# Attention and mixture-of-experts block on eight cores: order and queues of the first loads, and the place of the chosen-weight store on the sync queue

**Profile.** One profiled execution on the slowest core, in us unless ns is written; L12 is line 12 of the kernel. 1 busy time (PEld: TensorE's weight loads), 2 busy tenths in 40 slices (PEclk: granted clock), 3 DMA queues, 4 the chain that ended last, 5 costly groups with the idle time before them and its releaser, 6 DMA issues.

```text
span 160.4 us, 3727 instructions; the slowest of 8 cores (156.3 to 160.4 us)
## 1 busy us (share of the span) xinstructions
PE 145.4 (91%) x973; PEld 91.6 (57%) x973; DVE 115.7 (72%) x271; ACT 94.9 (59%) x166; POOL 103.1 (64%) x106
## 2 busy tenths in 40 slices
PE   5839999989887987989989999999999999999992
PEld 4616866756452535346545675766667575666551
DVE  0743878796699988987978869687887969545312
ACT  3036479755683343377675757687474755657621
POOL 2203363639999981665677686999868586877600
PEclk9995799999999999999999999999999999999999
DMA  5679900000795888738305315041441515000001
GB/s 132 109 243 301 349 32 14 0 0 19 196 240 174 233 176 277 197 79 210 84 7 131 94 42 130 2 131 19 117 117 21 145 56 131 5 0 0 0 4 65
DMA packets 8167, 17.20 MB, mean 107 GB/s; under 512 B 2052, under 2 KB 3332, under 8 KB 8020
## 3 DMA queue, kind: packets, MB, share of 16 engines
q1 hardware_dynamic: 7572, 16.41, 37.6%
q10 hardware_dynamic: 576, 0.56, 1.4%
HBM read 14.63 MB, written 2.23 MB: 105 GB/s over the span
## 4 chain that ended last, share of the span: by engine, by line
PE 64%; DVE 14%; issue 8%; DMA 6%; ACT 4%; POOL 1%; DVEq 1%; ACTq 0%; POOLq 0%; SPq 0%
PE MB L631 8%; PE UB L492 6%; PE MSB L611 6%; DVE MX L1134 5%; PE GB L492 5%; DMA wa_raw<-attn_w 4%; PE UB L494 4%; PE GB L494 4%; PE GB L493 4%; PE UB L493 4%; PE YB L492 4%; PE YB L494 4%; PE YB L493 4%; PE MB L637 2%; DMA x_all<-x 2%
## 5 line engine op out<-in xcount | busy, mean ns | idle before, releaser
L976 POOL TENSOR_TENSOR chain<-chain,WB 128x512 f32<-128x512 f32 x32 | 40.9, 1284 | 13.0 <-DVE chain L1180 12.6
L1134 DVE TENSOR_REDUCE MX<-MSB 128x4 fp32r<-128x1024 f32 x32 | 39.0, 1218 | 1.6 <-PE MSB L611 1.6
L819 ACT ACTIVATE PT<-MSB 128x1024 f32<-128x1024 f32 x32 | 32.7, 1021 | 9.7 <-PE MSB L616 9.7
L835 ACT ACTIVATE chain<-GB 128x512 f32<-128x512 f32 x27 | 16.1, 597 | 26.8 <-PE GB L494 26.8
L1170 DVE SCALAR_TENSOR_TENSOR chain<-chain,GB 128x512 f32<-128x512 f32 x27 | 18.5, 685 | 14.0 <-ACT chain L835 14.0
L611 PE MATMUL MSB<-K,Q 24*128 24x256 f32 x128 | 16.1, 324 | 5.2 <-DVE MX L1134 3.3
L611 PEld LDWEIGHTS MSB<-K,Q 24*128 24x128 f32 x128 | 10.0, 183 | 18.5 <-issue 18.5
L1180 DVE SCALAR_TENSOR_TENSOR chain<-chain,UB 128x512 f32<-128x512 f32 x27 | 18.5, 687 | 1.9 <-PE UB L494 1.9
L971 POOL TENSOR_TENSOR qk<-chain,qk 128x512 fp32r<-128x512 f32 x14 | 18.1, 1292 | 2.4 <-ACT qk L855 2.3
L631 PE MATMUL MB<-PT,V 128*9 128x256 f32 x256 | 16.8, 380 | 0.3 <-ACT PT L819 0.3
L492 PE MATMUL UB<-xs,wm 128*128 128x512 f32 x34 | 16.4, 483 | 0.5 <-DVE chain L1177 0.4
(11 more groups left out here) (175 smaller groups left out, 283.3 us busy)
## 6 DMA issues: line engine op xcount, KB each, us to landing
WB<-wide SPq DMA_DIRECT2D x32, 256.0 KB, 4.3
stage<-moe_w SPq DMA_DIRECT2D x2, 768.0 KB, 13.5
spill<-qk SPq DMA_DIRECT2D x6, 256.0 KB, 4.6
wd<-moe_w SPq DMA_DIRECT2D x1, 1088.0 KB, 13.5
Q<-NM SPq DMA_DIRECT2D x64, 1.0 KB
K<-spill SPq DMA_DIRECT2D x4, 192.0 KB
Q<-spill SPq DMA_DIRECT2D x4, 192.0 KB
WB<-moe_w SPq DMA_DIRECT2D x1, 640.0 KB, 9.4
```

What stands on the lines that cost most here:

```text
L819: act.activation(PT[:, u % 2, hp, :], MSB[:, 2:4, :].rearrange("p e c -> p (e c)"), ACT.Exp, scale=1.0 / float(np.sqrt(np.float32(HD)))).t ...
L976: pool.tensor_tensor(chain[:, m % CHAIN, :], chain[:, m % CHAIN, :], WB[:, wide_slot(m), routed_rank[m] % 2, :], ALU.mult).then_inc(c_done, 1)
L1134: v.tensor_reduce(place, MSB[:, 0:2, :].rearrange("p e (q c) -> p e q c", q=QB), AX.X, ALU.max, negate=True).then_inc(mx_used, 1)
```

**Timings so far.**

- median of 3 runs: 161.74 us (161.07 to 163.57)
- the profiled execution's own time: 161.99 us
- its span, slowest core: 160.4 us (cores: 156.3 to 160.4 us)
- mean granted TensorE clock by core: 0.979 to 1.0 of full speed
- PE busy: 145.4 us (91%)
- PE weight loads: 91.6 us (57%)
- DVE busy: 115.7 us (72%)
- ACT busy: 94.9 us (59%)
- POOL busy: 103.1 us (64%)
- DMA packets, bytes: 8167, 17.20 MB

**Reference program.**

```python
xn = layernorm(x)                                  # 32 x 256 x 128, no scale or shift
# attention: 16 heads of 8, rotary tables on q and k
q, k, v = rope(xn @ Wq.T + bq), rope(xn @ Wk.T + bk), xn @ Wv.T + bv
attn = softmax(q @ k.T / sqrt(8)) @ v @ Wo.T + bo
# experts: 32 routed ones of width 64, one shared of width 128
scores = sigmoid(xn @ router.T); sfc = scores + router_b
# the best 2 of 4 groups (by the sum of their two best), of them the best 4 experts
w = 2.5 * scores[chosen] / (sum(scores[chosen]) + 1e-20)
mixed = sum(w[e] * (silu(xn @ gate[e].T) * (xn @ up[e].T)) @ down[e].T for e in chosen)
shared = (silu(xn @ sg.T) * (xn @ su.T)) @ sd.T
out = x + attn + mixed + shared
```

**Modification.** The projection weights are loaded directly behind the tokens and the head of the table, with no wait for the first tokens. The rest of the table (cosines, sines, small constants) moves from ScalarE's queue to SyncE's, where it waits for the second block of tokens; the first expert load and all behind it now wait for the projection weights. The biases follow the tokens on ScalarE's queue without a wait. In the steps, `keep_weights` (the wait for the turned weights and their two stores to `wide`) goes ahead of `put_max` (the wait for a unit's maxima and their four transfers into `Q4`); the reads back (`spread`) stay where they were.

```diff
--- before.py
+++ after.py
@@ -441,8 +441,10 @@
             for n in range(NTB // QB // 2):
                 sp.dma_start(x_all[:, n * QB:(n + 1) * QB, :], x[:, n * QB:(n + 1) * QB, :]).then_inc(x_in[n], 16)
             sp.dma_start(tab[:, 0:C_HEAD], table[:, 0:C_HEAD]).then_inc(id_in, 16)
-            sp.wait_ge(x_in[0], 16)
             sp.dma_start(wa_raw[:, :], attn_w).then_inc(wa_in, 16)
+            sp.wait_ge(x_in[1], 16)
+            sp.dma_start(tab[:, C_HEAD:C_END], table[:, C_HEAD:C_END]).then_inc(tab_in, 16)
+            sp.wait_ge(wa_in, 16)
             load_experts(0)
             sp.dma_start(rbias[:, :], router_b.rearrange("(a c) -> a c", a=1).broadcast_to([P, E])).then_inc(rbias_in, 16)
             load_experts(1)
@@ -452,18 +454,18 @@
 
             spreads = 0
             for s in STEPS:
+                for i in range(NT):
+                    if s == TURN_WEIGHTS[i] + 1:
+                        keep_weights(i)
                 for n in turned_at(s):
                     put_max(n)
                 if s == 1:
                     sp.wait_ge(stack_kept, 2)
                     sp.dma_start(raw(K4[MROW:P:QUAD, :, T:2 * T]), raw(K4[MROW:P:QUAD, :, 0:T])).then_inc(k_ones, 16)
-                for i in range(NT):
-                    if s == TURN_WEIGHTS[i] + 1:
-                        keep_weights(i)
-                        if i == 0:
-                            for w in range(WIDE_SLOTS):
-                                spread(w)
-                            spreads = WIDE_SLOTS
+                if s == TURN_WEIGHTS[0] + 1:
+                    for w in range(WIDE_SLOTS):
+                        spread(w)
+                    spreads = WIDE_SLOTS
                 done = sum(1 for m in range(MU) if 0 <= weigh_step[m] < s)
                 while spreads < NT * PAIRS // 2 and 2 * (spreads - WIDE_SLOTS + 1) <= done and s > TURN_WEIGHTS[2 * spreads // PAIRS] + 1:
                     spread(spreads)
@@ -865,11 +867,9 @@
 
             for n in range(NTB // QB // 2, NTB // QB):
                 act.dma_start(x_all[:, n * QB:(n + 1) * QB, :], x[:, n * QB:(n + 1) * QB, :]).then_inc(x_in[n], 16)
+            act.dma_start(bias[:, :], biases).then_inc(bias_in, 16)
             act.wait_ge(eps_set, 1)
             act.activation(unused[:, 0:1], eps[:, :], ACT.Sqrt)
-            act.wait_ge(x_in[NTB // QB // 2], 16)
-            act.dma_start(tab[:, C_HEAD:C_END], table[:, C_HEAD:C_END]).then_inc(tab_in, 16)
-            act.dma_start(bias[:, :], biases).then_inc(bias_in, 16)
             act.wait_ge(var_done, 1)
             act.activation(tmpb[:, :], var[:, :], ACT.Sqrt, bias=eps[:, :]).then_inc(std_done, 1)
             act.wait_ge(wa_in, 16)
```

**Forecast.** The prediction took the wait for the projection weights as the limit at the start and TensorE as the bound from about 21 us. It summed 161.7 - 2.2 - 0.7 (half of 1.5) = 158.8 us, range 157.3 to 161.0.

**After the run.** Run time went down by 1.2%.

The changed kernel takes 159.50 us (median of 4 runs, 159.21 to 159.64); the kernel before took 162.66 us in the 4 runs beside it (161.07 to 164.07). The ratio is 0.988 with a 95% interval of 0.9835 to 0.9924; all ratios here leave out the executions in which the cores of a die ran at a lower clock or that took over 1.5% longer than the fastest of the same kernel, which is why this one lies closer to 1 than the two medians. The profiled execution took 159.64 us, its span 158.1 us (before: 161.99 and 160.4).

A forecast was written before the change was run, and what follows sets the result against it.

The forecast's parts named there:

- without the wait the weights are issued sooner, and that is the gain: At the kernel's start: projection weights issued near 2.4 us instead of 4.18, landing by 6 to 8; ScalarE's tile starts 2.4 us sooner.
- The first term: Before the projections: ScalarE's tile starts at about 9.0 us instead of 11.39, GpSimd's weights give back 0.2; 2.2 us gained.
- The second term: At the projections: TensorE may stay at 2.4 GHz instead of 1.2 between 12 and 15 us; 1.5 us, even chance.
- TensorE is the bound from about 21 us on: From about 21 us: TensorE, 5.78 of 6 us busy between 28 and 34, carries the 2.2 us nearly whole to the end.
- The counter-case: At the start: projection weights share DMA engines with the last tokens and delay the statistics; tokens 2.5 us late give 162.5 us.
- The earlier store of the chosen weights: In the steps: it saves 2.33 us of the maxima's transfers on the queue, but nobody waits for the spread rows; zero.

**Why the prediction was right on the time and where it was wrong.**

The prediction was 158.8 us with a range of 157.3 to 161.0, and most of its chance on a change within 2%. Measured were 159.50 us and a ratio of 0.988 (0.9835 to 0.9924).

**Main cause.** In the kernel before, 640 KB of expert weights and 288 KB of table were issued within 0.4 us behind the 336 KB of projection weights. On four of the eight cores the copy of the projection weights then started only at 10.2 to 10.9 us, and the slowest core began its projections at 13.72 us. With nothing changed but a wait that holds the expert loads until the projection weights are there, the load took 3.3 to 4.5 us (before 3.7 to 6.6), the copy started by 8.9 us on all cores and the kernel took 159.94 us, ratio 0.988 (0.9797 to 0.9964), the ratio of the whole change. The gain is the end of the late cores' wait for weights that other loads had slowed. Whether these are the core's own expert loads or its neighbour's stays open. On the profiled slowest core the first projection starts 1.9 us sooner (13.72 to 11.82), and the span is 2.3 us shorter (160.4 to 158.1).

**The step "without the wait the weights are issued sooner, and that is the gain" failed.** It took the weights for the only late load and counted the later expert loads as nothing. Its landing time was nearly right: 6 to 8 us forecast, 7.1 to 8.2 measured. But with the early issue alone, where the weights were also there in time (copied from 8.7 us at the latest), the ratio was 1.0006 (0.9952 to 1.006, from the four shortest of ten executions). The 3 KB of biases, which had needed 7.2 to 9.4 us in the kernel before too, hidden there on the late cores, needed up to 9.3 us behind the table and beside the early expert loads, and VectorE waited 1.2 to 2.0 us for them on five cores. The time came out right because the change also held the expert loads back and put table and biases ahead of them; for the mechanism that the prediction gave, that was luck. The changed kernel protects weights, table and biases twice, by the hold and by their order ahead of the experts. Taking the hold away gave 159.34 us, putting table and biases back on the other queue 159.28 us: either protection was enough once the weights were issued early. The Trainium skill (DMA: Bandwidth & Descriptors, Queues, rings and completion order) says that each DMA engine "round-robins between the queue rows it has work for"; 3 KB on one queue taking 9.3 us beside expert loads on the other, and 4.3 us with these held, go with that, though no run here shows the turns themselves.

**The first term, 2.2 us, was nearly right in size, by the trace of one core.** This term is the earlier start of the projections. The prediction took the slowest core, core 7, for the kernel. In the profiled execution cores 0, 2, 4 and 6 had their weights at 7.5 to 8.2 us already and ended at 156.3 to 156.8 us; they gained nothing (157.1 to 157.7 after). A gain on the late cores could therefore not be more than the distance to them, 4.1 us. The 2.2 us were 1.9: the slowest core's last tokens landed late, so that its shift (the last value of the normalising) was ready at 9.70 us and not at 8.95; of these 0.75 us the steps up to the first projection product took back 0.45.

**The second term, the clock, has the right sign and the wrong size.** The prediction gave an even chance to 1.5 us from TensorE staying at 2.4 GHz, and so added 0.7. The clock did stay at 2.4 GHz where it had been 1.2 GHz between 12 and 15 us. From the first projection product to the end the slowest core took 146.7 us before and 146.3 after, so 0.4 us is what this term can have been worth in the change. With six idle matmuls that kept the clock up while the weights stayed late, core 7, the slowest of the kernel before, came to its first gate product 1.8 us sooner and to its end only 0.7 us sooner (146.0 us against 146.7, both counted from the first projection product). The lead was largely given back: between 28 and 34 us TensorE was busy 5.78 us of 6 on that core before, and 4.75 with the idle matmuls, with a new wait of 0.8 us for VectorE. So the prediction's step that TensorE is the bound from about 21 us on, and carries a lead to the end, failed for this term.

**The counter-case, weights that delay the tokens, didn't come.** In the changed kernel the shift of cores 0, 2, 4 and 6 starts 0.6 to 1.1 us later than before, but that of cores 3, 5 and 7 starts 0.8 to 1.1 us sooner. Over all traces it starts at 8.55 us in the mean with the early issue (40 core traces of five kernels) and at 8.62 with the late issue (24 of three kernels). The price of 162.5 us for this case also doesn't follow from the prediction's terms: tokens 2.5 us late on top of 158.8 make 161.3.

**The earlier store of the chosen weights was counted as zero, and no gain is seen.** With it put back the kernel took 159.37 us against 159.50. GpSimd then waited 0.5 us for the spread rows on one core, and that core ended at 157.3 us.

**What to carry to other kernels.**

On eight cores, look at the cores' spans and at the same load on several of them before you price a wait: a load that took 6.5 us on one core and 3.7 on another was crowded here, and holding back the big loads behind it gave the whole gain (ratio 0.988), while starting it sooner, alone, gave none (1.0006). When you move one small load forward, follow the next small one: here it had been just as late, behind the wait that was removed. And bound the gain by the cores that don't have the wait.

**What the runs showed of the hardware.**

- The neighbours of a pair got unequal parts of the loads in the profiled execution of the kernel before, 186 to 217 GB/s on the even cores against 56 to 83 on the odd ones between 4 and 7 us. In other executions the late cores were others: with the idle matmuls added, cores 0 and 7 had their weights last (11.2 and 10.9 us). What decides it stays open.
- The lower clock cost less at the end than where it fell. Before the first gate product it cost the slowest core of the kernel before 1.8 us there and at most 0.7 us at the end. With the fall between 20 and 24 us, among the expert products, two cores of one execution took about 1.5 us longer from the first gate product to the end (143.3 and 143.4 us) than two others with the full clock (141.7 and 141.9); no run isolates that one.
